# PE reads a slot's expert number ahead of the next first product instead of behind the row transposes

## What was changed

The load of the expert number of slot s - 1 stands first in a step, ahead of the first product of slot s. Its use stays where it was.

```diff
             def step(s, odd, buf, nth):
 
+                expert = expert_of(s - 1)
                 first_product(s, odd)
                 turn_rows(s + 1, buf, nth)
-                second_product(s - 1, 1 - odd, expert_of(s - 1))
+                second_product(s - 1, 1 - odd, expert)
```

## What the kernel has to compute

```python
for e in range(E):                                   # E = 12
    sel = top_idx == e                               # top 3 of 12 for each token
    mask = sel.any(axis=-1)
    w_e = jnp.sum(jnp.where(sel, ew, 0.0)) / jnp.maximum(sel.sum(), 1)
    h = jax.nn.relu(jnp.einsum('bsh,hi->bsi', x, w1[e]) + b1[e])   # 256 -> 640
    h = jnp.einsum('bsi,ih->bsh', h, w2[e]) + b2[e]                # 640 -> 256
    out = out + mask[..., None] * (w_e * h)
```

## The kernel as it stood

| | before |
|---|---|
| median of 3 runs | 297.7 us |
| the profiled execution's own time | 296.24 us |
| its span | 294.5 us |
| PE busy (matmuls) | 228.6 us, 78% |
| second products, L597, 350 matmuls | 83.3 us busy, 385 ns each |
| first products, L586, 700 matmuls | 84.0 us busy, 275 ns each |
| GpSimd / DVE / ACT busy | 113.3 / 144.5 / 98.2 us |
| granted PE clock, 140 to 260 us | 1.00 of full speed |

### Its profile

One profiled execution on the slowest core, in us unless ns is written; L12 is line 12 of the kernel. 1 busy time (PEld: TensorE's weight loads), 2 busy tenths in 40 slices (PEclk: granted clock), 3 DMA queues, 4 the chain that ended last, 5 costly groups with the idle time before them and its releaser, 6 DMA issues.

```text
span 294.5 us, 5132 instructions
## 1 busy us (share of the span) xinstructions
PE 228.6 (78%) x1407; PEld 191.4 (65%) x1408; DVE 144.5 (49%) x465; ACT 98.2 (33%) x296; POOL 113.3 (38%) x109
## 2 busy tenths in 40 slices
PE   8700406099518999999999999999999999899771
PEld 3400305074404998988898989998989888797360
DVE  0899999999585342333333333333333324232054
ACT  3590635143320423333334324334333332421000
POOL 8004051410004155454636454646364645525000
PEclk9965757556955999999999999999999999999965
DMA  6899999980101123324332324233333243423824
GB/s 175 261 380 371 371 371 369 372 284 23 48 1 36 38 36 43 67 38 70 41 66 40 66 36 71 39 68 42 65 39 68 37 60 45 53 36 37 218 85 142
DMA packets 28487, 34.67 MB, mean 118 GB/s; under 512 B 4257, under 2 KB 24157, under 8 KB 28349
## 3 DMA queue, kind: packets, MB, share of 16 engines
q1 hardware_dynamic: 21757, 25.38, 25.5%
q0 software_dynamic: 6720, 9.18, 20.4%
HBM read 25.51 MB, written 9.04 MB: 117 GB/s over the span
## 4 chain that ended last, share of the span: by engine, by line
PE 52%; DVE 21%; issue 10%; POOL 7%; DMA 7%; ACT 1%; SPq 1%; DVEq 0%; POOLq 0%
PE ps L597 20%; PE ps L586 20%; DVE work_sb L864 7%; DVE top L881 7%; PE ps L438 3%; POOL sum_of_even_slots L427 2%; PE ps L574 2%; POOL sum_of_odd_slots L427 2%; DMA x_sb<-in_x_dram 2%; DMA zT_all<-normed_rows,gather_idx 2%; DMA zT_all<-sum_of_even_slots 2%; POOL zT_all L390 2%; PE ps L525 1%; DMA sum_of_even_slots<-shared,scatter_idx 1%; DVE stats L784 1%
## 5 line engine op out<-in xcount | busy, mean ns | idle before, releaser
L597 PE MATMUL ps<-w_sb,shared 128*128 x350 | 83.3, 385 | 6.3 <-issue 6.0
L586 PEld LDWEIGHTS ps<-shared,slot_w 128*128 128x128 f32 x700 | 83.5, 192 | 2.8 <-ACT shared L742 1.1
L586 PE MATMUL ps<-shared,slot_w 128*128 128x128 f32 x700 | 84.0, 275 | 0.6 <-ACT shared L742 0.6
L597 PEld LDWEIGHTS ps<-w_sb,shared 128*128 128x128 f32 x350 | 63.7, 190 | 18.4 <-issue 11.1
L1084 DVE TENSOR_TENSOR shared<-ps,b_bc 128x256 f32<-128x256 f32 x35 | 14.9, 425 | 90.6 <-PE ps L597 90.6
L751 ACT ACTIVATE shared<-ps,b1T 128x128 f32<-128x128 f32 x175 | 48.9, 371 | 18.0 <-issue 15.4
L390 POOL DMA_INDIRECT zT_all<-normed_rows,gather_idx x35 | 35.2, 1005 | 36.2 <-DVE gather_idx L1032 25.8
L742 ACT COPY shared<-ps 128x256 f32<-128x256 f32 x35 | 13.0, 372 | 103.8 <-PE ps L574 103.8
L427 POOL DMA_INDIRECT sum_of_even_slots<-shared,scatter_idx x18 | 28.9, 1607 | 44.1 <-DVE shared L1086 44.1
L427 POOL DMA_INDIRECT sum_of_odd_slots<-shared,scatter_idx x17 | 28.5, 1674 | 34.4 <-DVE shared L1086 34.4
L1055 DVE COPY slot_w<-w_sb 128x1280 f32 x35 | 30.3, 869 | 21.9 <-issue 21.1
(11 more groups left out here) (162 smaller groups left out, 155.4 us busy)
## 6 DMA issues: line engine op xcount, KB each, us to landing
w_sb<-in_L_ffn_w_dram SPq DMA_DIRECT2D x24, 640.0 KB, 11.5
b_bc<-in_L_ffn_b_dram SPq DMA_DIRECT2D x1, 1536.0 KB
sum_of_even_slots<-zeros SPq DMA_DIRECT2D x1, 1152.0 KB, 13.0
sum_of_odd_slots<-zeros SPq DMA_DIRECT2D x1, 1152.0 KB, 13.8
x_sb<-in_x_dram SPq DMA_DIRECT2D x1, 1024.0 KB, 6.2
normed_rows<-x_sb SPq DMA_DIRECT2D x8, 128.0 KB, 3.1
a_sb<-sum_of_odd_slots SPq DMA_DIRECT2D x4, 256.0 KB, 4.7
zT_all<-sum_of_even_slots SPq DMA_DIRECT2D x4, 256.0 KB, 5.6
```

Source lines behind the costliest of these rows:

```text
L586: last = nc.tensor.matmul(hT_ps[odd][:, c, :], slot_w1[:, odd, k * HID + c * P:k * HID + (c + 1) * P], zT_sb[:, k, :], start=(k == 0), sto ...
L597: last = nc.tensor.matmul(y_ps[odd], hT_sb[:, odd, c, :], w2_flat[:, bass.ds(e * (HT * D) + c * D, D)], start=(c == 0), stop=(c == HT - 1))
```

## Forecast, written ahead of the run

The prediction took PE to set the pace in the slots. Closing about 8 of 11.2 us of PE holes gave 297.7 - 8 = 289.7 us, range 285.5 to 296.5.

## Timing with the edit

New time over old: 0.969, so faster.

| | before | after |
|---|---|---|
| median | 296.88 us (4 runs) | 288.12 us (4 runs, 286.42 to 288.56) |
| ratio, 95% interval | | 0.969 [0.9662, 0.9719] |
| the profiled execution's own time, its span | 296.24 us, 294.5 us | 288.56 us, 286.8 us |
| PE busy | 228.6 us | 223.8 us |
| start of a second product near 116 us to start of the last pair, 30 steps | 149.3 us | 140.8 us |

The change makes the kernel 3.1% faster. The chain of waits of the kernel after, 105 to 275 us (start us, us, what), answers to the earlier trace rows. From 189 to 211 us, and again from 227 us on, it leaves PE and goes through GpSimd's gathers and scatters; it comes back to PE by the landing of a gather, as the second half of the excerpt shows.

The account below looks back on a forecast made before the run.

Parts of the forecast that it names:

- a step without a hole: PE's slot steps: second product 2.16 us, first product 2.23 us and transposes 0.21 us run without standing still, together 4.60 us.
- 11.2 us on the holes: PE standing still between transposes and second product: 30 steps take 149.2 us, without holes 138.0 us.
- 8 us of that: Share of the 11.2 us of PE holes expected to close, giving 289.7 us; all closed would give 286.5 us.
- the reason for the holes: On PE, the expert number's load runs behind 20 short matmuls (2.23 us); behind 10 long ones queued work lasts about twice as long.
- GpSimd's wait of about 2.1 us before each scatter: GpSimd, last engine of a slot, waits for DVE, 33.6 us in 16 waits; shorter PE steps help until this slack is gone.
- shorter holes ahead of the first product: On PE, what stays of the 11.2 us of holes after about 8 us of them close.
- The rival that did not come: Load and three semaphore waits drain PE's queue every step: all 30 take 5.41 us, 13 us more, 311 us; slower by over 1%: 0.08.

## Looking back

### Why the prediction was nearly right in its time and wrong in its cause

**The main cause.** Before the change PE's instruction stream stood, in each step, at the transposes' wait for the rows that GpSimd had gathered. The load of the expert number stood behind that wait and could not begin until the gather had landed, 2.7 to 4.0 us after its issue; in all 30 steps its first register instruction starts 0.04 us after the landing. In 20 of 30 steps the rows landed so late that the load began 0.54 us or less ahead of the transposes, or behind them, and PE stood still ahead of its second product (10.4 us in 20 waits of its weight loads). The change puts the load ahead of the wait, and the holes are gone (one wait of 0.2 us): 296.88 to 288.12 us, ratio 0.969 [0.966, 0.972]. Two runs show the cause. With the load moved only between the first product and the transposes, just ahead of the wait, the kernel took 287.5 us, without a hole ahead of a second product. With the load left at its old place and each gather issued one slot earlier it took 283.9 us, without a hole.

**What was right.** The prediction measured a step without a hole at 4.60 us and 30 steps at 149.2 us, and put 11.2 us on the holes. The hole-free steps with early gathers take 138.1 us for 30, so the stake was 149.3 - 138.1 = 11.2 us. It expected 8 us of that and 289.7 us. The 30 steps gave back 8.5 us (149.3 to 140.8), and the medians differ by 8.8 us. In the profiled pair, 7.7 us apart (296.24 and 288.56), about 1.1 us went again in the first slots, where one gather took 4.58 us to land in the chain instead of 2.77 us. Why that gather was slow is not shown. The run with the load between the first product and the transposes began its 30 steps 1.0 us late too, for another reason: there the first product of the first slot took 4.29 us instead of 2.50 us.

**The step that failed: the reason for the holes.** The prediction said that the load "stands right behind short matmuls", so that "little work is queued while it runs", and that behind the long matmuls of the second product the same number of queued matmuls would last twice as long. The load ran behind the short matmuls in both test runs just named and left no hole. With the rows in time it begins 1.6 to 1.7 us ahead of the transposes in every step, and in the kernel before the second product's weight loads started 0.95 us after the load's first instruction (169.9 to 170.85 us), even with a hole. The 20 short matmuls, 2.23 us, cover that. The sign that the prediction passed over was that a third of the steps had no hole: a queue that is too short in every step would make holes in every step, and what changed from step to step was the landing of the gather, 3.4 us in a step with a hole and 2.8 us in the next one without.

**A second step that failed: GpSimd was called out of the way.** The prediction read GpSimd's wait of about 2.1 us before each scatter as slack, to be used up before GpSimd could matter. But each gather was issued behind a scatter, and that scatter waits for PE and DVE. So an engine that idles 2 us in each slot still set, by the order of its instructions, when the rows landed. With the gather ahead of that wait instead of behind it the kernel went to 283.9 us. A sign of it stood in the chain of the kernel before: for the last slots, from 231.9 to 270.7 us, it leaves PE and goes through GpSimd's scatters and gathers, two of which are these (112 to 282 us):

```profile
238.49 1.80 POOL sum_of_odd_slots L427
...
240.60 0.99 POOL zT_all L390
```

**Where the rest went.** The prediction expected the remainder as shorter holes ahead of the first product. There were none, so that 8 us of 11.2 came near the 8.5 us measured was luck. The remaining 2.7 us of the steps come from waits of the transposes for gathered rows, which are gone with the early gather: with the load out of the way PE's steps are shorter, and some gathers are late for the transposes themselves. The waits as listed make up less, 3.7 us with 2.1 us of it ahead of the 30 steps; the rest is taken to be the transposes and the second product behind such a wait, which run longer (0.44 us for 0.22 us and 2.19 us for 2.16 us in the chain). With both edits the kernel took 283.8 us, the same as with the early gather alone.

**The rival that did not come.** That the load and the three semaphore waits of the first product would drain PE in every step, to 311 us, is refuted by the steps of 4.61 us after the change.

**Left open.** The runs show that neither the load nor a semaphore wait that stands in its place begins before the wait for the rows is met (the last section has the rows). Whether matmuls that need no register would pass that wait leaves no record here. Why a gather lands after 2.7 us in one step and 4.0 us in another is not shown either.

### What to carry to other kernels

Where a hole shows "issue" ahead of a matmul with a computed address, read when the register load started, and look for a wait in front of it in program order: if its start follows a landing or a semaphore, the wait is the cause and not the load. Put register loads ahead of any wait that they don't need, and where the wait itself can be met earlier, at the engine that issues the transfer, do that first: here it was worth 13 us by the medians, 11.2 us of it in the 30 steps, and the move of the load nothing on top. An engine's idle time is no proof that the order of its instructions costs nothing.

### What the runs showed of the hardware

The wait for the rows is carried by the weight load of the first transpose (`PEld ps L574 <- DMA` in the list of waits), and still the register instructions behind it began only when the gather landed: at 173.8 us for transposes that ran at 175.34 us, so it was not PE's place in the matmuls that released them. It is not the load alone that is held. In the kernel after the change, the next record of PE's stream behind the transposes is a wait of the second product for DVE (L595). In the 29 steps from 121 to 254 us it starts 0.04 to 0.20 us after the gather's landing. For the gather that lands at 210.99 + 3.71 = 214.70 us, the record (210 to 216 us) and the last work of DVE ahead of it that L595 could wait for (212 to 215 us, ended at 212.93 us) are:

```profile
L595 PEldq EVENT_SEMAPHORE  x1: 51/51/51, 214.7 to 214.7; - x1
```

```profile
212.51 0.42 DVE L1085 TENSOR_TENSOR shared<-ps,b_bc 128x256 f32<-128x256 f32 x1 [2.35 <-PE ps L597]
```

The Trainium skill (Perfetto Trace Analysis, "Tensor Engine Instruction") draws the sequencer as free for the next instruction once a matmul or weight load is pushed to the wait queue. For the register instructions and the semaphore wait behind a weight load with an unmet wait these traces show otherwise, and the measurement decides.

GpSimd's record of a gather is 0.99 us long, while the rows land 2.7 to 4.0 us after its start. The Trainium skill (Perfetto Trace Analysis, "Summary: the profiler window per engine type") says that the end recorded for such a transfer is that of the writing of descriptors, not of the data; these numbers agree.
